# Expert slots with the hidden units on partitions, sends without clears, and side work spread over the steps

**Trace summary.** One profiled execution on the slowest core, in us unless ns is written; L12 is line 12 of the kernel. 1 busy time (PEld: TensorE's weight loads), 2 busy tenths in 40 slices (PEclk: granted clock), 3 DMA queues, 4 the chain that ended last, 5 costly groups with the idle time before them and its releaser, 6 DMA issues.

```text
span 462.2 us, 10225 instructions
## 1 busy us (share of the span) xinstructions
PE 398.0 (86%) x2428; PEld 324.8 (70%) x2428; DVE 339.4 (73%) x1299; ACT 206.6 (45%) x660; POOL 307.9 (67%) x369
## 2 busy tenths in 40 slices
PE   3888868366999999999999999997985999999950
PEld 3475635354799999976778888775774888888840
DVE  4788885538788888885767776878689566677782
ACT  1121204040677777754554554553442455555520
POOL 0548888888877777777346666665645777676670
PEclk9898785557799999999999999999898899999985
DMA  5996111113454444263311111112421353333756
GB/s 147 276 328 198 41 42 40 40 44 96 111 145 113 106 116 108 78 193 128 109 63 42 42 42 36 41 42 72 105 62 54 87 136 104 99 94 83 276 159 210
DMA packets 48150, 49.79 MB, mean 108 GB/s; under 512 B 8627, under 2 KB 37246, under 8 KB 47966
## 3 DMA queue, kind: packets, MB, share of 16 engines
q1 hardware_dynamic: 38680, 30.46, 24.5%
q0 software_dynamic: 8640, 17.84, 11.6%
q10 hardware_dynamic: 774, 0.84, 0.6%
HBM read 27.99 MB, written 21.12 MB: 106 GB/s over the span
## 4 chain that ended last, share of the span: by engine, by line
PE 60%; DVE 13%; POOL 12%; issue 6%; DMA 5%; ACT 1%; SPq 1%; DVEq 0%; POOLq 0%; ACTq 0%
PE banks L1271 49%; POOL regions L519 9%; PE banks L1275 8%; PE banks L1360 3%; POOL pause L509 3%; DMA parts<-results 3%; DMA results<-y_row,y_dest 1%; DMA base<-in_x 1%; POOL results L553 1%; DVE y_row L1053 1%; DVE act_row L1151 1%; DVE state_lo L1144 1%; DMA regions<-parts,pos 1%; ACT wgu_hi L617 0%; DVE blocks L978 0%
## 5 line engine op out<-in xcount | busy, mean ns | idle before, releaser
L553 POOL DMA_INDIRECT results<-y_row,y_dest x142 | 138.1, 973 | 56.9 <-issue 33.2
L519 POOL DMA_INDIRECT regions<-first_w,pos x64 | 62.9, 983 | 45.9 <-ACT hT L654 30.6
L519 POOL DMA_INDIRECT regions<-parts,pos x64 | 65.0, 1016 | 18.0 <-POOL pause L509 18.0
L654 ACT ACTIVATE hT<-banks,pcol 128x32 f32<-128x32 f32 x128 | 36.9, 288 | 52.9 <-PE banks L1271 52.3
L636 ACT COPY act_col<-banks 128x256 f32<-128x256 f32 x146 | 54.0, 370 | 11.0 <-PE banks L1275 10.1
L713 ACT ACTIVATE silu_row<-banks 128x256 f32<-128x256 f32 x75 | 28.8, 384 | 63.8 <-PE banks L1271 63.1
L1275 PE MATMUL banks<-const_sb,act_row 128*128 128x128 f32 x292 | 56.8, 277 | 0.0
L1271 PEld LDWEIGHTS banks<-hT,wh 128*128 128x128 f32 x256 | 39.2, 188 | 23.3 <-ACT hT L654 19.9
L1275 PEld LDWEIGHTS banks<-const_sb,act_row 128*128 128x128 f32 x292 | 41.7, 143 | 18.3 <-issue 1.8
L1151 DVE TENSOR_TENSOR act_row<-silu_row,banks 128x256 f32<-128x256 f32 x75 | 31.4, 420 | 28.8 <-ACT silu_row L713 26.1
L1271 PE MATMUL banks<-hT,wh 128*128 128x32 f32 x256 | 50.3, 279 | 0.0
(11 more groups left out here) (192 smaller groups left out, 855.1 us busy)
## 6 DMA issues: line engine op xcount, KB each, us to landing
parts<-results SPq DMA_DIRECT2D x16, 512.0 KB, 5.0
hT<-regions SPq DMA_DIRECT2D x71, 65.0 KB, 2.1
wgu<-regions SPq DMA_DIRECT2D x71, 65.0 KB, 1.9
results<-y_row,y_dest POOLq DMA_INDIRECT x142, 2.3
base<-in_x SPq DMA_DIRECT2D x12, 128.0 KB, 3.1
out<-base SPq DMA_DIRECT2D x20, 64.0 KB
regions<-const_sb SPq DMA_DIRECT2D x18, 65.0 KB
first_w<-in_L_ffn_W SPq DMA_DIRECT2D x1, 1024.0 KB, 8.1
```

The costliest lines, as they stand in the source:

```text
L519: pool.indirect_dma_start(regions[layer], bass.IndirectOffsetOnAxis(ap=poss[layer][q][:, t, k:k + 1], axis=0), hrows[layer][:, q, t, k, :] ...
L553: pool.indirect_dma_start(results[layer], bass.IndirectOffsetOnAxis(ap=y_dest[:, s:s + 1], axis=0), y_row[:, s, :], None).then_inc(results ...
L654: nc.scalar.activation(hT[:, hcols(n, step_col(s), B)], rnn_ps[:, p, step_col(s):step_col(s) + B], ACT.Tanh, bias=pcol[:, ROW_CB:ROW_CB + ...
```

**Old kernel.**

| | us |
|---|---|
| median of 3 runs (463.61, 469.23, 466.99) | 466.99 |
| the profiled execution's own time | 464.02 |
| its span | 462.2 |

**Computes.**

```
z = cond(x, fside, cond_1024)                 # degree 2 in x, per batch row: 27 coefficients
p = softmax((z @ Wg + bg) / 5); top 2 of 8    # gates normalised over the two
x1 = x + sum_e gate_e * (gelu(z @ W1[e] + b1[e]) @ W2[e] + b2[e])        # layer 0, hidden width 256
h  = scan over T: h_t = tanh(x1_t @ Wx + b + h_{t-1} @ Wh), h_0 = cond_1024
p = softmax(layernorm(h) @ gate_w.T); top 2 of 8
out = x1 + swiglu(h, shared) + sum_e w_e * swiglu(h, Wg[e], Wu[e], Wd[e])   # layer 1, hidden width 256
```

**Patch.**

- `rest` and its calls go: sends follow each other without a clear.
- Layer 0's slots are computed with hidden units on partitions. DVE copies the expert's W1 into a ring of three (copy_w1), PE multiplies each 128 columns of it by the turned rows, ACT adds b1 as the bias of two gelus of 128 columns each. turn_act and copy_act go for layer 0, and the down product stands at a lag of 4 slots instead of 5. Hidden tiles and results have three PSUM places each; the weights are copied two slots ahead; turned rows stand four slots ahead. W1's bias is no broadcast load any more but 16 rows of the parameter tile.
- The first table covers 16 slots (groups 0 and 1, blocks 0 to 2) instead of 32 (CUT = 1), and the second the 55 slots from 16 on. The late table's temporaries get a buffer of their own. The waits for landed rows are kept.
- POOL's factors for block 2 wait for the first group's choice.
- In the recurrence the down products are spread over steps 8 to 15 (DOWN_TILE_AT), the last ranks go to step 13, and additions of layer 0's results are moved (ONE_AT, LATE_ONE_AT).
- Layer 1's shared slots are computed like layer 0's, without turned tiles; its first two products stand ahead of the gate rows. Turned rows are issued ahead of the last ranks, down products at lag 3 instead of 4, and the waits between the scattered tiles of block 5 go.
- The last additions are done in halves of a block, one per slot from slot 60 on (add_half), and the last block is loaded and added in halves.

```diff
-CUT = 2
-ALL_SLOTS, FULL_SLOTS = TOPK * TOK // P + E - 1, (32, 40)
+CUT = 1
+ALL_SLOTS, FULL_SLOTS = TOPK * TOK // P + E - 1, (16, 40)
...
 ROWS_RING, OUT_RING, OUT_MARKS = 18, 24, 12
-AHEAD, ACT_LAG, DOWN_LAG = 3, (3, 2), (5, 4)
-STATE_RING, SILU_RING, ACT_RING = 4, 3, 4
+AHEAD, ACT_LAG, DOWN_LAG = (4, 3), 2, (4, 3)
+STATE_RING, SILU_RING, ACT_RING, WEIGHT_RING, WEIGHTS_AHEAD = (6, 4), 3, (8, 4), 3, 2
...
-ROWS_AT, COPY_ROWS_AT, RANKS_AT, LAST_RANKS_AT = 0, (1, 2), 1, 15
-PAIR_AT, SILU_AT, DOWN_AT = (((2, 3), (5, 6)), ((8, 9), (11, 12))), (4, 10), ((13, 14), (15, 15))
+ROWS_AT, COPY_ROWS_AT, RANKS_AT, LAST_RANKS_AT = 0, (1, 2), 1, 13
+PAIR_AT, SILU_AT = (((2, 3), (5, 6)), ((8, 9), (11, 12))), (4, 10)
+DOWN_TILE_AT = (8, 9, 11, 12), (14, 15, 15, 15)
 LOGIT1_AT, ROUTER_TANH_AT = (4, 7), 12
...
-ONE_AT = {0: (1,), 1: (4,)}, {0: (2, 3), 2: (5,), 3: (6,), 4: (7,)}
+ONE_AT = {0: (1,)}, {0: (2,), 2: (4, 5), 3: (6,), 4: (7,)}
+LATE_ONE_AT = GROUPS[CUT][-1]
...
+SUM_FROM = 60
+HALF_SUMS = -(-(ALL_SLOTS - SUM_FROM) // 4) * 4
...
+        up_ps = banks[:, 0:2, :]
         turned_ps, act_turned_ps = banks[:, 4:6, :], banks[:, 6:8, :]
+        def up_of(j):
+            return banks[:, j % DEPTH, 0:HID]
+        def result_of(layer, q):
+            return banks[:, 2 + q % 2 if layer else (7, 3, 5)[q % DEPTH], 0:D]
+        def turned_of(layer, r):
+            return banks[:, 4 + r % 2 if layer else (4, 6)[r % 2], 0:P]
...
-            buf = work[:, 0, :] if d >= 2 else stream[:, :]
+            buf = work[:, 0, :] if d >= 2 else parts_buf if d else stream[:, :]
...
+                if n < NB - 1:
+                    sp.dma_start(parts[:, n, :, :], result_rows[1][n]).then_inc(parts1_in[n], 16)
+                else:
+                    for half, landed in ((slice(0, BLK // 2), parts1_in[n]), (slice(BLK // 2, BLK), last_half_in)):
+                        sp.dma_start(parts[:, n, :, half], result_rows[1][n][:, :, half]).then_inc(landed, 16)
...
-            def rest():
-                rests[0] += 1
-                pool.memset(pause[:, :], 0.0).then_inc(rested, 1)
-                pool.wait_ge(rested, rests[0])
...
-                if layer and t and n < SPLIT:
+                if layer and t and n < SPLIT - 1:
...
                 for t in range(tiles_of(0, g)):
                     for k in range(TOPK):
-                        rest()
                         send(0, g, t, k)
...
             for n in range(1, POOL_FACTORS):
+                if n > 1:
+                    pool.wait_ge(chosen_ready[0], n - 1)
                 for c in (2, 1, 0):
                     factor(n, c)
...
-                        rest()
                         scatter1(SPLIT * NT * TOPK + i)
...
-            def gelu(j):
-                act.wait_ge(biased, j + 1)
-                if j >= ACT_RING:
-                    act.wait_ge(act_turned[0], j - ACT_RING + 1)
-                nc.scalar.activation(act_row[:, j % ACT_RING, :], silu_row[:, j % SILU_RING, :], ACT.Gelu).then_inc(slot_act[0], 1)
...
+            def gelu(j, e):
+                act.wait_ge(up_ready[0], j + 1)
+                if j >= ACT_RING[0]:
+                    act.wait_ge(result_ready[0], j - ACT_RING[0] + 1)
+                for c in range(NC):
+                    chunk = slice(c * P, (c + 1) * P)
+                    ins = nc.scalar.activation(act_col[0][:, j % ACT_RING[0], chunk], up_of(j)[:, chunk], ACT.Gelu,
+                                               bias=pcol[:, bass.ds(e * NC + ROW_B1 + c, 1)])
+                ins.then_inc(slot_act[0], 1)
...
+                for j in range(count):
+                    if j % READ == 0:
+                        d = int(j >= SLOTS[0])
+                        if j == FIRST_SLOT[d]:
+                            act.wait_ge(table_ready[d], 1)
+                        experts = table_values(act, d, j - FIRST_SLOT[d], READ, E - 1)
+                    if j + AHEAD[0] < count:
+                        copy_turned0(j + AHEAD[0])
+                    gelu(j, experts[j % READ])
+                load_tables(ACT.Silu)
                 copy_x1(0)
-                copy_act(0, count - 1)
...
+                    if q >= SHARED_SLOTS + lag:
+                        copy_act(q - lag)
...
-            def add_bias(j, e):
-                dve.wait_ge(up_ready[0], j + 1)
-                if j >= SILU_RING:
-                    dve.wait_ge(slot_act[0], j - SILU_RING + 1)
-                dve.tensor_tensor(silu_row[:, j % SILU_RING, :], up_ps[:, j % 2, 0:HID], b1[:, bass.ds(e * HID, HID)], ALU.add).then_inc(biased, 1)
+            def copy_w1(j, e):
+                if j >= WEIGHT_RING:
+                    dve.wait_ge(up_ready[0], j - WEIGHT_RING + 1)
+                dve.tensor_copy(slot_w1[:, j % WEIGHT_RING, :], w1[:, bass.ds(e * HID, HID)]).then_inc(weight_ready, 1)
...
-                lag = DOWN_LAG[0]
-                experts = []
-                for j in range(LAYER_SLOTS[0]):
-                    if j % READ == 0:
-                        d = int(j >= SLOTS[0])
-                        experts = [*experts[-lag:], *table_values(dve, d, j - FIRST_SLOT[d], READ, E - 1)]
-                    k = j % READ + min(j - j % READ, lag)
-                    add_bias(j, experts[k])
+                lag, count, experts = DOWN_LAG[0], LAYER_SLOTS[0], {}
+                for j in range(-WEIGHTS_AHEAD, count + lag):
+                    w = j + WEIGHTS_AHEAD
+                    if w < count:
+                        if w % READ == 0:
+                            d = int(w >= SLOTS[0])
+                            experts.update(enumerate(table_values(dve, d, w - FIRST_SLOT[d], READ, E - 1), w))
+                        copy_w1(w, experts[w])
                     if j == 1:
                         write_table(1)
                     if j >= lag:
-                        gate_result(0, j - lag, experts[k - lag])
-                for j in range(LAYER_SLOTS[0] - lag, LAYER_SLOTS[0]):
-                    gate_result(0, j, experts[k - (LAYER_SLOTS[0] - 1 - j)])
-                    if j == FIRST_X1_AT:
+                        gate_result(0, j - lag, experts[j - lag])
...
-                if ahead:
+                if ahead and i != LATE_ONE_AT:
...
                     multiply(i - 1, 0)
+                    if i == LATE_ONE_AT:
+                        add_one(i + 1)
+                        sum_x1(i + 1)
...
-                    gates(1, i - 1, (i - 1) % 3)
+                    if ahead:
+                        gates(1, i - 1, (i - 1) % 3)
+                    else:
+                        gate_values(1, i - 1)
+                        multiply_slot(0)
+                        multiply_slot(1)
+                        gate_rows(1, i - 1, (i - 1) % 3)
...
-                    if q - SHARED_SLOTS in SUM_AT:
-                        add_parts(SUM_AT.index(q - SHARED_SLOTS))
+                    if q - SHARED_SLOTS >= SUM_FROM:
+                        add_half(q - SHARED_SLOTS - SUM_FROM)
...
+            def add_half(piece):
+                n, k, half = piece // 4, piece // 2 % TOPK, slice(piece % 2 * BLK // 2, (piece % 2 + 1) * BLK // 2)
+                if piece % 4 == 0:
+                    dve.wait_ge(parts1_in[n], 16)
+                if k:
+                    dve.wait_ge(half_added, 2 * n + piece % 2 + 1)
+                dve.tensor_tensor(base[:, n, half], base[:, n, half], parts[:, n, k, half], ALU.add).then_inc((half_added, summed)[k], 1)
...
-            def hidden_slot(j, e):
+                nc.tensor.transpose(turned_of(layer, r), rows[layer][:, s, 0:D], ident).then_inc(turned[layer], 1)
+            def hidden_slot(j):
+                if j >= DEPTH:
+                    pe.wait_ge(slot_act[0], j - DEPTH + 1)
+                pe.wait_ge(weight_ready, j + 1)
                 pe.wait_ge(state_ready[0], j + 1)
-                if j >= 2:
-                    pe.wait_ge(biased, j - 1)
-                mm(up_ps[:, j % 2, 0:HID], state0[:, j % STATE_RING, :], w1[:, bass.ds(e * HID, HID)]).then_inc(up_ready[0], 1)
+                for c in range(NC):
+                    chunk = slice(c * P, (c + 1) * P)
+                    ins = mm(up_of(j)[:, chunk], slot_w1[:, j % WEIGHT_RING, chunk], state0[:, j % STATE_RING[0], :])
...
-                mm(up_ps[:, q % 2, :], hT[:, hcols(NB - 1, q * P, P)], sw_raw[:, 0:2 * HID]).then_inc(up_ready[1], 1)
-            def turn_act(layer, j):
-                pe.wait_ge(slot_act[layer], j + 1)
-                if j >= 2:
-                    pe.wait_ge(act_copied[layer], j - 1)
-                elif layer and j == 1:
+                for c in range(2 * NC):
+                    chunk = slice(c * P, (c + 1) * P)
+                    ins = mm(up_ps[:, q % 2, chunk], sw_raw[:, chunk], hT[:, hcols(NB - 1, q * P, P)])
+                ins.then_inc(up_ready[1], 1)
...
             def slot_down(layer, j, w, at):
-                pe.wait_ge(act_copied[layer], j + 1)
-                if j >= 2:
```

(35 more changed lines are left out.)

156 lines of the change are left out of this document (84 added, 72 removed).

**Predicted.** The prediction took POOL's scatter to hold the front, PE layer 0's slots, then the recurrence and POOL's late tail. Its terms summed to -31.0 us: 433.0 own time, 436.0 against the median 467.0, forecast 435, range 424 to 450 (own 428 to 442).

**After the run.** New time over old: 0.955, so faster.

The changed kernel takes 445.81 us (median of 4 runs, 441.61 to 446.79), the kernel before 465.77 beside it. The ratio is 0.955, 95% interval 0.946 to 0.964; a second series of the same kernel gave 0.955, 0.948 to 0.962 (447.10, 6 runs, 438.27 to 449.96). Forecast were 435 and a gain of 31 us; measured are about 20. The time lies in the stated range (424 to 450), but above the narrower range that I gave the forecast itself (428 to 442).

The account below looks back on a forecast made before the run.

Parts of the forecast that it names:

- Steady slots: Layer 0's slots on PE: period from 1.21 to about 1.00 us, -13.9 us over 66 steady slots (bounds -14.5 to -6.6).
- Rival A: Layer 0's slots: another engine takes them, period up to 1.11 instead of 1.00, 7.3 us lost, time 443; chance 0.13.
- Front and start: Before the steady slots: front -9.3 us without clears and waits (bounds 0 to -12), start of the slots +1.5 (0 to +4).
- the first copy behind the late table's sums: Start of layer 0's slots: first weights copied only after these sums, PE idles some 5 us; +1.5 us (0 to +4).
- the chain's shift of 2.6 us: Front: TensorE's 4.09 us wait goes, its next work comes some 2.6 us earlier, and this runs through DVE's chain.
- Rival C: The front does not follow: a hold of some 6 us by PE replaces the landing wait, time 441; chance 0.11.
- POOL's arrears: Block 1 of the recurrence: result sends end near 202, block 1 asks at 199.5 and waits; +1.5 us (0 to +5).
- recurrence -2.8: Recurrence: last steps of a block carry less PE work, saving 0.46 us in six blocks, -2.8 us (0 to -3).
- -1.3 forecast for the recurrence: First to last tanh: the prediction's terms added up by stage, among them POOL's arrears +1.5 and recurrence -2.8 us.
- Tail: End of the kernel: POOL follows PE at 1.26 instead of 3.5 us, -3.3; last addition in halves, -0.7; -4.0 (-1 to -5).
- My sign for the tail: End of the kernel: the forecast is right if POOL's last send starts within 1.5 us of its gating.
- Rival B: Result sends: DVE's copy shuts POOL out, 71 sends take 34 us more, time 469, decisive from 0.44 us per send; chance 0.04.

**Why the prediction was right or wrong.**

*Steady slots, right.* Period 1.00 as forecast (-13.9), PE the bound (busy 60.00 of 60 us), DVE's copy 0.28. Rival A (another engine takes the slots) fell: a further 128-column copy on DVE cost 0.012 a slot.

*Front and start, right in sum in one of two profiles.* In the second profile the logits come 2.8 earlier (forecast 2.6), the tanh wait is gone, and the recurrence starts 22.8 earlier (forecast 23.7). What I put at the wrong place is the first copy behind the late table's sums: I wrote that PE idles some 5 us there at a cost of 1.5. From the last logits to the first hidden product it takes 20.4 us in both profiles, 17.2 with the clears alone removed, so 3.2 are lost in the front; the stretch from there to the first tanh came out 1.6 to 1.7 better than its forecast.

*The front's clock, missed.* The forecast took the chain's shift of 2.6 us as given. PE's granted clock from 40 to 44 us (third figure from the right), in the first profile and in the second one of the same kernel:

```profile
40.00:44.00 4.00, 4.00 (x8) 2.01 (x8) 0.91 (x3) 0.59 (x1) 2.85 (x3) 0.50 0.12 38
```

```profile
40.00:44.00 4.00, 4.00 (x13) 1.91 (x12) 3.06 (x5) 0.73 (x2) 3.12 (x3) 1.00 0.10 33
```

From 36 to 40 PE had been busy for 2.84 and 2.85 us (at a granted 0.88 and 1.00), so how busy it was ahead of the stretch does not tell the two apart. Six products of the polynomial take 5.33 us in the one and 2.74 in the other, and the work behind them, which stood 0.7 later before, stands 3.9 later. Until the last logits this grows to 5.6 and shrinks again to 3.7 (89.61 against 85.89). So 3.2 us come from this stretch, and the account of the rest is not closed. Rival C (a hold of 6 us by PE) did not come true as put: the first profile's front is 6.3 short of its forecast, C's size, but 3.2 of it is the place of the first copy, in both profiles, and the rest this spread. I argued for C that TensorE runs at half clock through the front, and that was misread: in the kernel before, the granted clock of each ten us is 0.73 to 1.00 until 70 us, and 0.50 to 0.64 only from 70 to 100.

*POOL's arrears, right in kind, too small, and placed once where there were two.* Block 1 lost 2.0 (I took 1.5). The path to it was not as I had it: I let the result sends start near 111 and end near 202, but POOL scattered until 116.6, so they ran from 116.94 to 208.02; the recurrence, too, started later than forecast, and the two shifts largely cancel, so that the nearness of 2.0 to 1.5 is in part luck. But I wrote "recurrence -2.8", each block 0.46 shorter, with no thought of what then is late. The steps did shrink (a block without a stop takes 13.14 instead of 13.55). The down product moved from step 15 to 14, though, waits for the chain that begins at POOL's power, and POOL is just as busy: but for the first tile of a block, each tile's two sends wait for those of the tile before to land, and tiles follow at 3.05 us or a little more (252.10, 255.15, 258.19 in blocks 4 and 5). An estimate of three times 3.05, 2.5 for the first tile and 1.24 for the power gives 12.9 a block; from power to power the second profile shows 12.68 at the least, and 13.4 on average over four blocks. The steps now take 13.14, so POOL has next to nothing in hand, and a delay stays. In the first profile POOL idled 2.39 us ahead of the send at 240.58, in the block before the stop; why is open. There blocks 4 and 5 stopped 1.35 each and block 7 0.7; in the second profile blocks 4 and 5 did not stop. This is the term that was mis-sized: -1.3 forecast for the recurrence, +3.7 and +0.7 measured.

*Tail, wrong.* The step that failed is "POOL follows at 1.26 behind PE instead of in arrears of 3.5": the arrears arise in the last slots themselves, where PE has only down products left and DVE gates 0.66 to 0.82 us apart while a send takes 1.27. Lag 3 instead of 4 changes nothing in this (3.53 before, 3.48 after); without additions beside these sends, 0.7 went. My sign for the tail, a last send within 1.5 us of its gating, did not come.

*Rival B, refuted.* It decided from 0.44 a send on; the whole change put 0.014 on one (1.274 us apart before, 1.288 after), and the further half copy nothing. Kernels with the same copy lie between 1.27 and 1.30, so even the 0.014 is within the spread. The Trainium skill, SBUF — State Buffer, "SBUF: two separate sides", would have each fp32 copy hold the port pair for its whole length. With one copy a slot and with one and a half, no such loss shows here. In the tail sends did lengthen, to 1.17 to 1.36 beside additions of two SBUF tiles; that is like the send of 1.44 in the front before, and no run here isolates it.

**What to carry to other kernels.**

When a stage is made faster, recompute for each other engine in it how much work it has per unit, and compare it with the new period, not with its idle time before: here POOL had 1.29 us of sends per slot of 1.00, and about 13 per block of 13.14. An engine that runs without a gap through two stages turns up as a wait in the third. And where TensorE's clock falls in the stages that wait (0.50 for 6 us of the head), a gain of 2 to 4 us upstream can be lost downstream. Take a second profile of the unchanged kernel before you explain such a difference: here the two differ by 7.8 us, and the stops in blocks 4 and 5 were in one of them only.

**What the runs showed of the hardware that I had not expected.**

The same kernel's profiled executions took 446.12 and 438.27 us, and 3.2 of the difference came from one stretch of the front at half clock. Some profiles also show a short stretch at half clock inside the recurrence, with PE busy throughout, as in the changed kernel here (the clock is 0.58 and 0.57, and was 1.00 before and after):

```profile
206.00:208.00 2.00, 2.00 (x10) 1.78 (x10) 0.22 (x1) 0.31 (x2) 1.69 (x2) 0.58 0.20 66
208.00:210.00 2.00, 2.00 (x10) 1.82 (x11) 0.76 (x4) 0.35 (x2) 1.07 (x2) 0.57 0.10 33
```

Two steps take 1.71 and 1.68 instead of 0.88 there, 1.6 us in all. Of the twelve profiles of the changed kernel and its variants, it lies in block 1 in this one, in block 4 or 6 in seven others, and in none in four; the kernel before without its clears shows one in block 1 as well. What sets it off was not found. In block 1 of the changed kernel it cost nothing, since POOL's power was late anyway: the block took 15.16 with it and 15.17 without.

A clear of 128x256 that is waited for takes POOL 0.61 us between two sends and 0.41 in a row of 16.
